# A block with linear attention and a sparse feed-forward network: output norm folded into Wo, state summed in PSUM, statistics in batches

### What does this kernel compute?

```python
mod = silu(c) @ wmod                       # sa, ca, ga, sb, cb, gb; |ga| and |gb| are raised to 0.25
h = layernorm(x) * (1 + ca) + sa
q, k, v = silu(h @ Wq), silu(h @ Wk), h @ Wv       # 16 heads of 16 features; rope on q and k
out = ((q @ k.T) * tril) @ v                       # per head, no softmax
out = out * sigmoid(h @ Wg1 @ Wg2)
out = (out - mean) / sqrt(var + 1e-5) * ln_w + ln_b
x = x + ga * (out @ Wo)
h = layernorm(x) * (1 + cb) + sb
a = gelu(h @ input_patterns.T).mean(over the rows) # 2048 patterns of 256 features
# top 256 of a -> 1024 units, gelu, top 128 -> softmax-weighted value -> 2048, gelu, top 256 -> one row of 256
x = x + gb * row
```

### Which lines change?

- The output norm is no longer applied to the gated output. Its weight, its mean over the features and ga are put into Wo (`fold_norm`, and three VectorE instructions), ln_b @ Wo becomes a row that GpSimd adds to x, and 1/sqrt(var) is applied to Wo's result as it is added to x. The gated output `og` itself is transposed; ScalarE writes its high part and VectorE its low part.
- The state is summed in a PSUM bank, in blocks of 64 x 64 features, chunk by chunk. VectorE writes each chunk's masked copy straight from PSUM (`carry`), twice per tile.
- The statistics of x are taken in five batches, the last of them in step 4, with one power for each batch.
- The patterns are split into high and low parts over nine steps (4 to 12) and not over six. The groups of pattern products begin one slot later, wait only for the pieces that they use, and the first two share a bank. gb is spread in step 11.

```diff
-PAT_STEPS = range(4, 10)
+PAT_STEPS = range(4, 13)
 X_PIECES = (1, 2, 4)
+BATCHES = ((0, 1), (1, 2), (2, 4), (4, 6), (6, 8))
...
-            n = GROUPS * (step - FFN_LAG) + g
-            if step < FFN_LAG or n >= B * JIN * 2:
+            n = GROUPS * (step - FFN_LAG) + g - 1
+            if step < FFN_LAG or not 0 <= n < B * JIN * 2:
                 return None
             return n // (JIN * 2), n % JIN, n // JIN % 2, n
+        def group_bank(n):
+            return ps_f[1] if n < 2 else ps_f[n % 2]
...
+        def batch_of(t):
+            return [first <= t < end for first, end in BATCHES].index(True)
...
+        def pat_pieces_of(j):
+            return -(-(j + 1) * P * len(PAT_STEPS) // NIN)
...
-            power(0, 0)
+            def x_power(batch):
+                first, end = BATCHES[batch]
+                pool.wait_ge(x_ve, batch + 1)
+                pool.tensor_tensor(x_rstd[:, first:end], x_var_eps[:, first:end], nhalf[:].broadcast_to((P, end - first)),
+                                   ALU.pow).then_inc(x_rstd_ready, 1)
+            x_power(0)
+            x_power(1)
             for step in range(NT + 6):
-                t = tiles(step, 5)
-                if t is not None:
-                    pool.wait_ge(z_hi_ready, t + 1)
-                    pool.tensor_tensor(z_lo[:], zT[:], z_hi[:].bitcast(F32), ALU.subtract).then_inc(z_lo_ready, 1)
...
+                if step in (3, 4, 5):
+                    x_power(step - 1)
...
-                t = tiles(step, 3)
-                if t is not None:
-                    pool.wait_ge(state_ready, t + 1)
-                    if t == 0:
-                        pool.wait_ge(sel_in, 16)
-                    wait(pool, out_ps, t - 1)
-                    pool.tensor_tensor(state_bd[:, t % 3].rearrange("p s k n -> p (s k) n"),
-                                       state[:, t % 2].rearrange("p s k n -> p (s k) n"),
-                                       diag.unsqueeze(1).broadcast_to((P, 2 * KT, P)), ALU.mult).then_inc(bd_ready, 1)
                 if step == 4:
                     pool.wait_ge(wo_hi_ready, 1)
-                    pool.tensor_tensor(wo_lo[:], wo_ga[:], wo_hi[:].bitcast(F32), ALU.subtract).then_inc(wo_ready, 1)
+                    pool.tensor_tensor(wo_lo[:], wo_raw[:], wo_hi[:].bitcast(F32), ALU.subtract).then_inc(wo_ready, 1)
+                t = tiles(step, 4)
+                if t is not None:
+                    pool.wait_ge(yb_ready, 1)
+                    pool.wait_ge(xh_ready, t + 1)
+                    pool.tensor_tensor(x_all[:, t, :], x_all[:, t, :], yb_rows[:], ALU.add).then_inc(xb_ready, 1)
...
-                    act.wait_ge(zT_ps, t + 1)
-                    if t == 0:
-                        act.wait_ge(sel_in, 16)
+                    act.wait_ge(ogT_ps, t + 1)
                     wait(act, x1T_ps, done(step - 1, 5))
-                    wait(act, z_lo_ready, t)
-                    z_ps = turned(step - 1)
-                    for k in range(KT):
-                        last = act.activation(zT[:, k, :], z_ps[:, E + k * P:E + (k + 1) * P], ACT.Identity,
-                                              scale=ln_sb[:, 0, k:k + 1], bias=ln_sb[:, 1, k:k + 1])
-                    last.then_inc(zT_ready, 1)
+                    wait(act, y_ps, t)
+                    act.activation(z_hi[:].rearrange("p k n -> p (k n)"), turned(step - 1)[:, E:2 * E], ACT.Copy).then_inc(z_hi_ready, 1)
...
-                    act.wait_ge(wo_ga_ready, 1)
-                    act.activation(wo_hi[:], wo_ga[:], ACT.Copy).then_inc(wo_hi_ready, 1)
+                    act.wait_ge(wo_fold_ready, KT)
+                    act.activation(wo_hi[:], wo_raw[:], ACT.Copy).then_inc(wo_hi_ready, 1)
...
-                mm(ps_f[0][:, 0:E], selrows[0:B, :], gate_rows[0:B, :]).then_inc(gates_ps, 1)
-                pe.wait_ge(gates_ps, 1)
-                mm(ps_f[0][:, E:2 * E], spread[96:96 + B, :], gate_rows[96:96 + B, :]).then_inc(gates_ps, 1)
+                mm(ps_f[1][:, E:2 * E], selrows[0:B, :], gate_rows[0:B, :]).then_inc(gates_ps, 1)
+            def spread_last_gate():
+                pe.wait_ge(blocks_ready[0], NT)
+                mm(ps_s[0][:, 0:E], spread[96:96 + B, :], gate_rows[96:96 + B, :]).then_inc(gates_ps, 1)
+            def fold_norm():
+                pe.wait_ge(wo_ga_ready, 1)
+                pe.wait_ge(lnw_mean_ready, 1)
+                pe.wait_ge(blocks_ready[0], 1)
+                for i, column in enumerate((lnw_mean, ln_sb[:, 1, :])):
+                    for k in range(KT):
+                        last = mm(ps_s[0][:, i * E:(i + 1) * E], column[:, k:k + 1].broadcast_to((P, P)), wo_ga[:, k, :],
+                                  i == 0 and k == 0, k == KT - 1)
+                last.then_inc(fold_ps, 1)
...
+                if n < JIN:
+                    pe.wait_ge(pat_ready[0], pat_pieces_of(j))
+                    pe.wait_ge(pat_ready[1], pat_pieces_of(j))
                 if n == 0:
-                    pe.wait_ge(pat_ready[0], len(PAT_STEPS))
-                    pe.wait_ge(pat_ready[1], len(PAT_STEPS))
-                    pe.wait_ge(wo_ga_ready, 1)
-                    pe.wait_ge(gb_ready, 1)
-                    pe.wait_ge(mod_ready, 4)
-                if n == 1:
-                    pe.wait_ge(zT_ready, FFN_LAG - 4)
+                    pe.wait_ge(z_lo_ready, FFN_LAG - 4)
                     pe.wait_ge(h3T_ready, FFN_LAG - 5)
+                if n == 2:
+                    pe.wait_ge(bd_ready[0], NT)
                 if n % JIN == 0:
                     pe.wait_ge(h3_lo_ready, n // JIN * (TPB // 2) + TPB // 2)
-                wait(pe, gelu_done, n - 1)
+                wait(pe, gelu_done, n if n == 1 else n - 1)
                 rows = slice(j * P, (j + 1) * P)
                 toks = slice(half * FREE, (half + 1) * FREE)
                 terms = [(w, a, k) for k in range(KT) for w, a in ((pat_hi, h3_hi), (pat_hi, h3_lo), (pat_lo, h3_hi))]
                 for i, (w, a, k) in enumerate(terms):
-                    last = mm(ps_f[n % 2][:, :], w[:, k, rows], a[:, k, toks], i == 0, i == len(terms) - 1)
+                    last = mm(group_bank(n)[:, :], w[:, k, rows], a[:, k, toks], i == 0, i == len(terms) - 1)
                 last.then_inc(f_ps, 1)
...
-            def state_products(t):
-                for s, rows in enumerate((slice(0, CH), slice(0, P))):
-                    for k in range(KT):
-                        last = mm(ps_o[:, (s * KT + k) * P:(s * KT + k + 1) * P],
-                                  qk_rot[rows, t % 3, E + k * P:E + (k + 1) * P], v_sb[rows, t % 4, k * P:(k + 1) * P])
-                last.then_inc(kv_ps, 1)
+            def state_products(t, chunk):
+                rows = slice(chunk * CH, (chunk + 1) * CH)
+                for k in range(KT):
+                    for h in range(2):
+                        at = slice(k * P + h * CH, k * P + (h + 1) * CH)
+                        last = mm(ps_f[0][h * CH:(h + 1) * CH, k * CH:(k + 1) * CH],
+                                  qk_rot[rows, t % 3, E + at.start:E + at.stop], v_sb[rows, t % 4, at],
+                                  t == 0 and chunk == 0 and k == 0, True)
+                last.then_inc(state_ps[chunk], 1)
...
+                if step == FFN_LAG + 1:
+                    spread_last_gate()
...
-                    pe.wait_ge(bd_ready, t + 1)
+                    pe.wait_ge(bd_ready[0], t + 1)
+                    wait(pe, bd_ready[1], t)
                     pe.wait_ge(blocks_ready[0], t + 1)
                     pe.wait_ge(blocks_ready[1], t + 1)
                     pe.wait_ge(v_ready, t + 1)
                     wait(pe, og_ready, t)
-                    wait(pe, state_ready, done(step - 1, 3))
...
+                if step == 4:
+                    fold_norm()
...
-                    wait(pe, state_ready, t)
-                    wait(pe, og_ready, done(step, 4))
-                    wait(pe, x1_ready, done(step, 5))
-                    state_products(t)
+                    if t == 0:
+                        pe.wait_ge(mod_rows_ready, 2)
+                    wait(pe, bd_ready[1], t)
+                    state_products(t, 0)
...
+                    if step == 4:
+                        pe.wait_ge(wo_fold_ready, KT)
+                        pe.wait_ge(yb_ready, 1)
                     head_products(t)
...
-                    pe.wait_ge(z_ready, t + 1)
+                    pe.wait_ge(og_ready, t + 1)
                     if t == 0:
                         pe.wait_ge(mod_ready, 4)
-                    wait(pe, zT_ready, t)
+                        pe.wait_ge(wo_ga_ready, 1)
+                    wait(pe, z_lo_ready, t)
                     wait(pe, h3T_ready, done(step, 6))
                     if step >= FFN_LAG:
                         pe.wait_ge(rot_ready, NT)
-                    turn(z[:, t % 2, :], KT, into=turned(step)[:, E:2 * E]).then_inc(zT_ps, 1)
```

(190 more changed lines are left out.)

3 lines of the change are left out of this document (removed).

### What did one profiled run look like?

One profiled execution on the slowest core, in us unless ns is written; L12 is line 12 of the kernel. 1 busy time (PEld: TensorE's weight loads), 2 busy tenths in 40 slices (PEclk: granted clock), 3 DMA queues, 4 the chain that ended last, 5 costly groups with the idle time before them and its releaser, 6 DMA issues.

```text
span 195.2 us, 4391 instructions; the slowest of 8 cores (190.8 to 195.2 us)
## 1 busy us (share of the span) xinstructions
PE 165.8 (85%) x1642; PEld 118.7 (61%) x1642; DVE 111.9 (57%) x394; ACT 87.2 (45%) x245; POOL 53.6 (27%) x85
## 2 busy tenths in 40 slices
PE   0239799699989898999999999999699998888791
PEld 0114578587878787888887878888444434333451
DVE  2147695969898989885434130800276208736753
ACT  3061785846968677678444654545400003200000
POOL 5011344574757676661413140000000000000000
PEclk9999999969999999999999999999957999979998
DMA  5999910000000000000000002999999970000003
GB/s 82 260 272 290 309 71 5 2 3 0 3 0 2 5 0 5 0 3 0 0 3 0 0 0 59 268 333 304 368 304 338 301 247 4 0 2 3 0 3 107
DMA packets 10740, 19.31 MB, mean 99 GB/s; under 512 B 1200, under 2 KB 7776, under 8 KB 10336
## 3 DMA queue, kind: packets, MB, share of 16 engines
q1 hardware_dynamic: 10368, 18.79, 31.1%
q10 hardware_dynamic: 352, 0.25, 0.6%
HBM read 18.51 MB, written 0.52 MB: 98 GB/s over the span
## 4 chain that ended last, share of the span: by engine, by line
PE 66%; DVE 16%; issue 7%; DMA 5%; POOL 2%; ACT 2%; SPq 1%; DVEq 0%
PE ps_f L763 28%; PE ps_o L763 13%; PE ps_qk L763 6%; PE ps_s L763 6%; DMA w_raw<-wk 5%; PE ps_v L763 4%; DVE reached L1427 3%; PE ps_t L830 3%; PE ps_t L763 2%; DVE xh L1137 2%; DVE stats L1124 1%; PE ps_f L830 1%; DVE flags L1451 1%; POOL rstd L514 1%; DVE state L1348 1%
## 5 line engine op out<-in xcount | busy, mean ns | idle before, releaser
L617 ACT ACTIVATE ps_f<-ps_f 128x512 f32<-128x512 f32 x32 | 18.7, 586 | 22.5 <-PE ps_f L763 22.5
L763 PE MATMUL ps_f<-h_hi,pat_hi 128*128 128x512 f32 x64 | 25.6, 401 | 0.0
L763 PE MATMUL ps_f<-h_hi,pat_lo 128*128 128x512 f32 x64 | 25.0, 391 | 0.0
L763 PE MATMUL ps_f<-h_lo,pat_hi 128*128 128x512 f32 x64 | 25.0, 390 | 0.0
L763 PEld LDWEIGHTS ps_f<-reached,ones_b 128*128 128x128 bf16 x320 | 10.1, 98 | 18.5 <-DVE reached L1427 16.3
L514 POOL TENSOR_TENSOR rstd<-var_eps,nhalf 128x1 f32<-128x1 f32 x24 | 14.0, 591 | 26.2 <-DVE var_eps L1132 26.2
L763 PE MATMUL ps_t<-filler,ones_b 128*128 128x512 bf16 x59 | 19.6, 416 | 0.5 <-ACT oa L755 0.3
L763 PE MATMUL ps_f<-reached,ones_b 128*128 128x15 bf16 x320 | 12.3, 172 | 5.7 <-DVE reached L1427 5.3
L763 PEld LDWEIGHTS ps_f<-h_hi,pat_lo 128*128 128x128 f32 x64 | 12.0, 188 | 2.6
L763 PEld LDWEIGHTS ps_f<-h_hi,pat_hi 128*128 128x128 f32 x64 | 12.0, 188 | 2.4
L763 PEld LDWEIGHTS ps_f<-h_lo,pat_hi 128*128 128x128 f32 x64 | 12.0, 188 | 2.2
(11 more groups left out here) (211 smaller groups left out, 375.3 us busy)
## 6 DMA issues: line engine op xcount, KB each, us to landing
wp_sb<-wp_t SPq DMA_DIRECT2D x2, 4096.0 KB, 24.1
pat_raw<-pat_t SPq DMA_DIRECT2D x1, 2048.0 KB, 10.0
outpat_sb<-outpat SPq DMA_DIRECT2D x1, 2048.0 KB, 16.7
wmod_sb<-wmod SPq DMA_DIRECT2D x1, 1024.0 KB, 9.8
wout_sb<-wout_t SPq DMA_DIRECT2D x1, 1024.0 KB, 15.9
wmod_sb<-wmod SPq DMA_DIRECT2D x1, 512.0 KB, 6.9
x_all<-x SPq DMA_DIRECT2D x1, 512.0 KB, 10.0
pv_sb<-pv SPq DMA_DIRECT2D x1, 512.0 KB, 13.0
```

The lines of the kernel that those rows point to most:

```text
L617: act.activation(ps_f[n % 2][:, :], ps_f[n % 2][:, :], ACT.Gelu, accum_out=acc[:, b, j, half:half + 1]).then_inc(gelu_done, 1)
L763: return pe.matmul(out_ap, lhsT, rhs, start=start, stop=stop, skip_group_check=True)
```

### How long did it take before?

| | us |
|---|---|
| Time, median of 3 runs | 200.0 (198.56 to 200.19) |
| Profiled execution, its time | 197.09 |
| Its span, slowest core (3) | 195.2; the cores lie between 190.8 and 195.2 |
| Granted TensorE clock, cores | 0.961 to 0.988 |
| Busy in the span: TensorE, VectorE, ScalarE, GpSimd | 165.8, 111.9, 87.2, 53.6 |

### What happened to the run time?

Run time went up by 2.5%.

The changed kernel takes 204.18 us (median of 4, 201.68 to 205.73) where the kernel before takes 199.43 us (median of 4) beside it. The ratio is 1.0251, 95% interval 1.0187 to 1.0314: slower by 2.5%. Forecast was 196.0 us. The profiled execution took 204.11 us; its spans lie between 198.2 and 202.3 us (before: 190.8 to 195.2).

A forecast was written before the change was run, and what follows sets the result against it. A VectorE-TensorE loop was taken to bound steps 5 to 8, TensorE the stretch from 80 us. Gains of 3.6 us there, at best 0.5 us in step 4 and a near-even later balance summed to 4 us: 196.0 us, range 192.5 to 199.5.

The forecast's parts named there:

- share a bank and wait for the last carry: From 80 us, where the first pattern groups share a PSUM bank: TensorE gives back about 1 us.
- A gain of 0.8 us in each of four and a half attention steps: Steps with VectorE and TensorE both busy: net 0.8 to 1 us less VectorE work, taken as 0.8 us each, 3.6 us.
- The forecast's base of 9.75 us a step: Steps 5 to 8: three successive steps between output products, 38.16 to 67.41 us, take 29.25 us, 9.75 us each.
- Step 4, with "0.5 us gained at best": Step 4 loses the 1.80 us mask wait, but gains 1.7 us of fold matmuls and about 0.8 us gating delay.
- A loss of 0.5 us of state products in each of two steps from 80 us on: From 80 us, with TensorE busy throughout: 0.5 us less state-product work in each of two steps.
- The rival in the forecast, a serial chain in step 4 and a second wait per step: Chain costs 3 us net, second carry's wait eats the gain, pattern groups add 1 us: 204 us; slower by over 1%: 0.09.

### Why was the prediction wrong?

The forecast was 196.0 us, 4 us faster; the kernel became 2.5% slower.

The main cause of the loss is the bank that the first two groups of pattern products share. The state sum holds the other bank until its last carry (the masked copy that VectorE takes of it), so the second group has to wait for the gelu of the first. On ScalarE that gelu stands behind the evictions of three tiles and a table load of 1.28 us. TensorE sits still for 3.2 us on every core, and its granted clock is then 0.5 on six of eight cores for some 3 to 10 us. Step 10, in which the pattern products begin, grows from 13.0 us to between 16.5 and 20.6 us. With nothing but this order of groups put into the kernel before, it took 203.44 us against 196.72 us (ratio 1.033). With everything of the change kept and only the groups moved apart, it took 196.67 us against 196.72 us.

That last pair shows a second failure. Without that wait the change costs nothing, but the forecast gain is not there either.

Point by point:

- The forecast took 1 us for the place where the first pattern groups "share a bank and wait for the last carry". This is the step that failed. The shared bank was named, but the wait was another one: the second group waits 3.2 us for the first one's gelu, while no wait stands ahead of the third group, which is the one that needs the last carry. In place of 1 us the step grew by 3.5 to 7.6 us. The forecast did not follow ScalarE's queue at that point: the first gelu moved from ahead of the evictions to behind them, and took the table load with it. In the kernel before the same table load ran ahead of the evictions, while TensorE had other groups to do. The late gelu alone costs nothing: in the kernel with the groups moved apart it came later still, and no group waited for it. The forecast also counted no clock. The changed kernel, timed twice, had ratios of 1.0251 and 1.0229; with twelve matmuls whose results nothing reads put into the wait it was 1.0117. So the clock behind the wait costs about 1.2%, some 2.3 us, and the wait itself about as much.
- The clock follows what TensorE did just before: it is at 1.00 up to the pause of 3.2 us, then at 0.5 (the lower of its two levels, 1.2 GHz) on six cores, and at 1.00 throughout when matmuls fill the pause. The Trainium skill, in "TensorE: Matmul & The Clock Gate", section "What's actually happening", says that the default state is throttled and that activity releases the throttle; the trace agrees.
- A gain of 0.8 us in each of four and a half attention steps: this term failed by its size. Steps 6 to 8 fell from 9.39 to 9.1 us, 0.3 us each. The single rows came as forecast (z normalisation gone, two carries of 0.41 us, state products of 0.45 us twice), but VectorE's busy time in such a step fell by 0.5 us, from 8.84 to 8.35 us, and not by 0.8 to 1 us, and TensorE's wait ahead of the output product grew from 0.53 to 0.74 us. With the state alone put back as before such a step took 8.90 us, so the state in PSUM gives 0.2 us back. The way in which it does so is not shown: no wait stands ahead of the carries or of the state products, but two VectorE instructions for the second norm, its high part and its normalisation, last 0.65 and 0.74 us where they last 0.36 and 0.40 us with the state put back. The forecast's base of 9.75 us a step was too high as well; it was the mean of three steps, of which the first took 10.48 us on that core because the clock had fallen, and the others 9.39 us.
- Step 4, with "0.5 us gained at best": the interval between its output product and the next went from 9.33 us to between 9.6 and 10.9 us. The four products that fold the norm into Wo took 1.7 us as estimated. The wait of 1.80 us for the mask on GpSimd did go, but TensorE reaches the next output product no earlier, with the fold's products and shorter waits ahead of it, such as one of 0.64 us before the gate product on core 5.
- Not forecast: in the kernel before, the clock falls to 0.5 for about 3 us on four of eight cores after that 1.80 us wait, and their step 5 lasts 10.3 to 10.5 us instead of 9.05 us. In the changed kernel no core shows this, and step 5 lasts 8.6 us. Core 5, one of the four, is 1.5 us quicker through steps 4 to 9; core 0, which had no such dip, takes 54.9 us for them before (a pattern group of 1.4 us taken off) and 55.0 us after. The attention steps as a whole gained little beside the dip.
- A loss of 0.5 us of state products in each of two steps from 80 us on: in step 10 it was more, from 1.28 us before to 0.38 us in the kernel with the wait filled. Two things that the forecast does not name take it back. The empty first slot of step 10 leaves TensorE idle for 0.86 to 1.02 us ahead of the output product, where the kernel before had a pattern group to run, and the product that spreads gb, moved from step 4 to a place where TensorE has no idle time, costs 0.8 us.
- The rival in the forecast, a serial chain in step 4 and a second wait per step, gave 204 us, close to the measured time. That was luck. Its mechanism did not make the loss: with both parts kept and the pattern groups apart, the kernel is level with the one before.

With the folded norm and the batches, and the state as before, the kernel takes 196.61 us against 197.04 us, which is the same. Steps 6 to 8 are 0.5 us shorter each there, step 5 is 0.4 us longer, step 10 1.06 us longer, 0.8 us of it by the moved gb product, and the stretch from step 11 to the last gelu 0.4 us longer. What makes step 5 and that last stretch longer stays open.

### What carries over to other kernels?

When a change takes a PSUM bank for longer, price it where the next user of that bank starts: follow the queue of the engine that has to free it, with its table load and all that stands ahead in its order, and not the duration of the one instruction. A pause of TensorE can cost twice, once as the wait and again at half clock behind it; here a wait of 3.2 us went with a step longer by up to 7.6 us. A sum of durations removed from a busy engine is an upper bound: here the rows promised 0.8 to 1 us a step, that engine's busy time fell by 0.5 us and the step by 0.3 us. And a small product that is moved from a step with idle time to one without costs its whole length, here 0.8 us.

### What did the runs show of the hardware?

- Behind the same 3.2 us pause the clock fell on some cores and not on others: in one trace it did not fall on cores 3 and 4, in another only core 7 was spared. The time of the slowest core takes the worst of eight draws. With the groups moved apart, the longest pause behind the first group was 0.86 us, and the clock stayed at 1.00 on all cores.
- In one trace of the changed kernel, and in no other, the clock was 0.81 from about 126 us (cores 0 to 3) or 128 us (cores 4 to 7) until about 144 us. In that execution the stretch from step 11 to the last gelu took 44.77 us on core 5; in the second trace of the same kernel, without the 0.81, it took 42.65 to 42.68 us, so it cost core 5 about 2.1 us. The Trainium skill, in "TensorE: Matmul & The Clock Gate", section "Seeing it yourself", tells of a peak-current limiter that takes a whole die to 13/16 of the clock once three of its cores run dense matmuls. The value and the common start on the cores of a die agree. But all eight cores ran the same dense products in the six other traces at 1.00, so here it came in one traced execution of seven.
- The first gelu's table load took 1.28 us, in the kernel before as well; there TensorE had pattern groups to run meanwhile and did not wait for it.
